# Counting edge pairs: one comparison for twelve one-hots, the carry product last, stores shared by two queues, head rows fetched in three stages

**Profiler page.** The page is one execution under the profiler, slowest core; times in us unless marked ns, Lnnn a source line. Parts: engine busy times, 40 slices in busy tenths (PEclk is TensorE's granted clock), DMA queues, the critical chain, the costliest instruction groups (busy, mean ns, idle before and its releaser), DMA issues. The chain is left out here.

```text
span 6009.0 us, 82537 instructions
## 1 busy us (share of the span) xinstructions
PE 3296.3 (55%) x20870; PEld 2502.4 (42%) x20873; DVE 3518.1 (59%) x13221; ACT 1113.5 (19%) x3332; POOL 3439.9 (57%) x4313
## 2 busy tenths in 40 slices
PE   2000210004665886466628978978977878853443
PEld 1000010002544674355525545645656777752333
DVE  8000731019997998577767347347367878864443
ACT  0000000004775111011100000000005666620000
POOL 4777267754877876477701732722724657606775
PEclk9999655557987555555558978978989999975555
DMA  7000000003766774344427748757823556602222
GB/s 313 3 3 3 26 16 15 3 14 100 208 201 212 225 219 136 86 101 102 87 35 156 178 107 163 186 104 153 193 54 103 157 141 166 155 25 53 53 52 46
DMA packets 953259, 653.91 MB, mean 109 GB/s; under 512 B 602162, under 2 KB 850620, under 8 KB 948924
## 3 DMA queue, kind: packets, MB, share of 16 engines
q1 hardware_dynamic: 827324, 407.77, 26.7%
q0 software_dynamic: 125568, 241.94, 15.8%
HBM read 440.85 MB, written 208.61 MB: 108 GB/s over the span
## 5 line engine op out<-in xcount | busy, mean ns | idle before, releaser
L288 POOL DMA_INDIRECT recordsS<-sortS_rS,sortS_addrS x416 | 439.0, 1055 | 252.4 <-issue 124.3
L896 POOL DMA_INDIRECT fild_g<-table,fild_ring x416 | 395.5, 951 | 270.7 <-ACT fild_ring L910 144.3
L896 POOL DMA_INDIRECT gatBp_g<-table_head,gatBp_ring x416 | 415.0, 998 | 224.1 <-issue 123.7
L288 POOL DMA_INDIRECT recordsD<-sortD_rD,sortD_addrD x392 | 401.2, 1023 | 183.3 <-issue 119.1
L960 PE MATMUL fild_ps<-fild_g,fild_oh 128*128 128x128 f32 x832 | 213.2, 438 | 349.2 <-DMA fild_g<-table,fild_ring 208.3
L846 PE MATMUL pairs_p_b<-pairs_blk,pairs_oh 128*128 128x256 f16 x1024 | 274.4, 297 | 173.2 <-ACT pairs_blk L869 108.0
L164 POOL DMA_INDIRECT gcn0e_held_source<-in_edge_attr,recD x172 | 168.8, 981 | 317.7 <-POOLq L86 265.6
L960 PEld LDWEIGHTS fild_ps<-fild_g,fild_oh 128*128 128x128 f32 x832 | 185.2, 327 | 377.1 <-DVE fild_oh L1011 257.5
L164 POOL DMA_INDIRECT gcn2e_held_source<-in_edge_attr,indexS x172 | 168.8, 982 | 246.7 <-POOLq L86 194.7
L869 ACT CAST pairs_blk<-pairs_p_b 128x512 f16<-128x512 f32 x512 | 282.4, 587 | 126.7 <-DMA pairs<-pairs_blk 79.7
L1023 DVE TENSOR_TENSOR fil_agg<-fil_agg,fild_ps 128x128 f32 x416 | 119.5, 287 | 294.5 <-PE fild_ps L960 249.1
(11 more groups left out here) (713 smaller groups left out, 10524.7 us busy)
## 6 DMA issues: line engine op xcount, KB each, us to landing
gcnw_strip<-pairs SPq DMA_DIRECT2D x150, 800.0 KB, 6.4
pairs<-pairs_blk SPq DMA_DIRECT2D x768, 64.0 KB
pairs<-sortD_blank SPq DMA_DIRECT2D x27, 1600.0 KB, 38.3
gatAp_g<-head_rows SPq DMA_DIRECT2D x104, 272.0 KB, 2.8
gatAp_rowb<-loc SPq DMA_DIRECT2D x104, 256.0 KB, 3.8
gatBp_rowb<-loc SPq DMA_DIRECT2D x104, 256.0 KB, 3.3
attD_g<-attrD SPq DMA_DIRECT2D x104, 256.0 KB, 4.1
attS_g<-attrS SPq DMA_DIRECT2D x104, 256.0 KB, 4.2
```

The source lines that it names most:

```text
L288: pool.indirect_dma_start(self.rec_dram, bass.IndirectOffsetOnAxis(ap=self.addr[:, c:c + 1], axis=0), self.r[:, c, :], None, bounds_check= ...
L896: pool.indirect_dma_start(rows(u, k), None, table, bass.IndirectOffsetOnAxis(ap=ring[:, u, k:k + 1], axis=0)).then_inc(gathered[u], 16)
```

**Starting point.**

| stretch, us from the span's start | what runs | granted clock | busy us PE / DVE / ACT / POOL |
|---|---|---|---|
| 1329.9 to 1416.5 | list stage, second part; GpSimd's last instruction is at 1333.46 | | |
| 1417 to 1902 | pair counting | 0.91 | 310.10 / 463.84 / 356.30 / 384.66 |
| 1980 to 2400 | first attention pass, and what follows it | 0.50 | 334.05 / 384.00 / 54.61 / 304.07 |

**Task.**

```python
def reference(x, src, dst, edge_attr_256, edge_weight, edge_weight1, ...):
    edge_index = jnp.stack([src, dst])
    h = jnp.maximum(_layernorm(x, axis=-1), 0.0)
    x = x + _L0_gnn_ref(h, edge_index, edge_weight1, ...)   # attention, 8 heads then 1
    ...

# in the first attention layer
proj = (x @ W).reshape(N, H, F)
scores = jax.nn.leaky_relu(s_src[src] + s_trg[trg] + s_tp, 0.2)
out = jax.ops.segment_sum(proj[src] * att, trg, num_segments=N)

# in the second layer (graph convolution), three times over the same edges
agg = jax.ops.segment_sum(h[src] * enorm, dst, num_segments=n)
diff2 = (tau[src] - tau[dst]) ** 2
gg = jnp.tanh(jax.ops.segment_sum(diff2, src, num_segments=n) / out_cnt)
```

**Patch.** All keys become bfloat16 and stand doubled, next to each other, so that one `tensor_tensor` comparison per round makes all twelve one-hots of 128 columns. The first lane's "keep" matrix no longer comes from ScalarE. TensorE does the source and target products of a round first, the first of them 256 columns wide with a block of zeros behind the target one-hots, and the carry product last; each lane has a PSUM bank of its own. In three of eight rounds GpSimd stores lane 2 instead of SyncE. The groups of head rows are now fetched 16 in the list stage (three buffers), 32 in pair counting and 56 in the attention pass (before: 0, 56 and 48).

```diff
--- before.py
+++ after.py
@@ -127,9 +127,9 @@
             link(nc.gpsimd.tensor_tensor(C.after16[:], C.ones[:], C.before[:], ALU.subtract))
 
 
-FETCH = {"heads": 56, "heads late": NG - 56, "gat": 24, "source": 43, "attention": 28, "attention late": 27}
-HOLD = {"heads": 8, "heads late": 4, "gat": 4, "source": 6, "attention": 4, "attention late": 4}
-FIRST = {"heads": 0, "heads late": 56, "gat": 0, "source": 24, "attention": 153, "attention late": 181}
+FETCH = {"heads early": 16, "heads": 32, "heads late": NG - 48, "gat": 24, "source": 43, "attention": 28, "attention late": 27}
+HOLD = {"heads early": 3, "heads": 8, "heads late": 4, "gat": 4, "source": 6, "attention": 4, "attention late": 4}
+FIRST = {"heads early": 0, "heads": 16, "heads late": 48, "gat": 0, "source": 24, "attention": 153, "attention late": 181}
 LAG = 2
 
 
@@ -213,7 +213,6 @@
 NI = 1024
 LANES = 4
 NG_ITEMS = NI // LANES
-FIRST_LANE = NG_ITEMS
 PLANE = 16
 NE = 32
 STRIP = P * NT
@@ -533,7 +532,7 @@
                 sp.wait_ge(j.rec_loaded, 16)
 
 
-def list_items(nc, C, rec, key_src, key_dst, key_keep, chained, places):
+def list_items(nc, C, rec, keys, places):
 
 
 
@@ -629,10 +628,16 @@
             p_e = ph.ps("p_e", [P, 512])
             names = "chain iotas based stood picked given col_taken turned asked"
             chain, iotas, based, stood, picked, given, col_taken, turned, asked = (ph.sem(x) for x in names.split())
+            early = HeadFetch(nc, C, ph, C.head_table, "heads early")
             block = ph.block()
 
             def whole(q):
                 return p_q[q][:].rearrange("p a b -> p (a b)")
+
+            def twice(v):
+                return v.unsqueeze(2).to_broadcast([P, NI, 2])
+
+            key_src, key_dst, key_keep = (keys[:, q] for q in range(3))
 
             @block.gpsimd
             def _(pool):
@@ -646,6 +651,9 @@
                 nc.gpsimd.iota(trash[:, whole_rows:NI], [[1, NI - whole_rows]],
                                base=(KEPT_STRIPS + NI // NT) * STRIP, channel_multiplier=0,
                                allow_small_or_imprecise_dtypes=True).then_inc(iotas, 1)
+                for k in range(FETCH["heads early"]):
+                    early.step(pool, k)
+                early.finish(pool)
 
             @block.vector
             def _(dve):
@@ -675,7 +683,7 @@
                     dve.wait_ge(stood, k + 1)
 
                 dve.wait_ge(picked, 1)
-                V.ts(key_src[:], whole(0), -1.0, ALU.add)
+                V.ts(key_src, twice(whole(0)), -1.0, ALU.add)
                 V.link(nc.vector.tensor_copy(tmp2[:], whole(1)))
                 V.tt(row[:], kiota[:], whole(2), ALU.add)
                 nc.vector.memset(same[:], 0.0).then_inc(col_taken, 1)
@@ -683,7 +691,7 @@
 
                 V.stt(tmp[:], whole(0), -1.0, row[:], ALU.add, ALU.is_equal)
                 V.tt(tmp[:], tmp[:], tmp2[:], ALU.mult)
-                V.ts(key_dst[:], tmp[:], -1.0, ALU.add)
+                V.ts(key_dst, twice(tmp[:]), -1.0, ALU.add)
                 V.link(nc.vector.tensor_copy(col[:], whole(1)))
                 V.ts(valid[:], kiota[:], incl[:, 3:4], ALU.is_lt)
 
@@ -711,8 +719,7 @@
                 V.ts(seg[:], seg[:], 1.0, ALU.is_ge)
 
                 V.link(nc.vector.tensor_copy(same[:, 0:NI], tmp[:]))
-                V.link(nc.vector.tensor_copy(chained[:], same[:, 0:FIRST_LANE]))
-                V.ts(key_keep[:], same[:, 0:NI], pcol[:, 0:1], ALU.mult, -1.0, ALU.add)
+                V.ts(key_keep, twice(same[:, 0:NI]), pcol[:, 0:1], ALU.mult, -1.0, ALU.add)
                 V.ts(tmp2[:], same[:, 1:NI + 1], -1.0, ALU.mult, 1.0, ALU.add)
                 V.tt(valid[:], valid[:], tmp2[:], ALU.mult)
 
@@ -764,23 +771,38 @@
                 nc.tensor.transpose(p_e[0:1, P:2 * P], ext[:, 1:2], C.ident[:]).then_inc(turned, 1)
 
 
-def count_pairs(nc, C, a, key_src, key_dst, key_keep, chained, places):
+def count_pairs(nc, C, a, keys, places):
 
 
 
 
     OH, KB = 4, 8
     with Phase(nc, "pairs") as ph:
-        oh = ph.sb("oh", [P, OH, 3, LANES, P], BF16)
+        hots = 3 * LANES
+        oh = ph.sb("oh", [P, OH * hots + 1, P], BF16)
         blk = ph.sb("blk", [P, KB, LANES, 2 * P], F16)
-        p_b = [ph.ps(f"p_b{q}", [P, LANES, 2 * P]) for q in range(2)]
-        opened, matched, held = ph.sem("opened"), ph.sem("matched"), ph.sem("held")
+        p_b = [ph.ps(f"p_b{q}", [P, LANES, 512]) for q in range(2)]
+        opened, matched = ph.sem("opened"), ph.sem("matched")
         summed = [ph.sem(f"summed{h}") for h in range(LANES // 2)]
         kept = [ph.sem(f"kept{h}") for h in range(LANES // 2)]
         stored = [[ph.sem(f"stored{q}_{g}") for g in range(KB)] for q in range(LANES)]
         block = ph.block()
 
         heads = HeadFetch(nc, C, ph, C.head_table, "heads")
+
+        lent = LANES - 2
+        lent_rounds = (1, 4, 6)
+
+        def places_of(eng, name, lanes, g):
+            regs = [eng.alloc_register(f"{name}{q}_{g}_{k}") for q in lanes for k in range(KB)]
+            eng.load(regs, places[0:1, :].rearrange("o (q g) -> o q g", q=LANES)[:, lanes[0]:lanes[-1] + 1, g:g + KB])
+            at = [eng.snap(r, donate=True, min_val=0, max_val=(STRIPS - 1) * STRIP - 1) for r in regs]
+            return {q: at[i * KB:(i + 1) * KB] for i, q in enumerate(lanes)}
+
+        def store(eng, at, q, g):
+            eng.wait_ge(kept[q // 2], g + 1)
+            rows = C.pairs[bass.ds(at[q][g % KB], STRIP), :].rearrange("(p i) n -> p i n", p=P)[:, 0, :]
+            eng.dma_start(rows, blk[:, g % KB, q, :]).then_inc(stored[q][g % KB], 16)
 
         @block.sync
         def _(sp):
@@ -788,15 +810,10 @@
             lanes = range(LANES - 1)
             for g in range(NG_ITEMS):
                 if g % KB == 0:
-                    at = {}
-                    for q in lanes:
-                        regs = [sp.alloc_register(f"place{q}_{g}_{k}") for k in range(KB)]
-                        sp.load(regs, places[0:1, q * NG_ITEMS + g:q * NG_ITEMS + g + KB])
-                        at[q] = [sp.snap(r, donate=True, min_val=0, max_val=(STRIPS - 1) * STRIP - 1) for r in regs]
+                    at = places_of(sp, "place", lanes, g)
                 for q in lanes:
-                    sp.wait_ge(kept[q // 2], g + 1)
-                    rows = C.pairs[bass.ds(at[q][g % KB], STRIP), :].rearrange("(p i) n -> p i n", p=P)[:, 0, :]
-                    sp.dma_start(rows, blk[:, g % KB, q, :]).then_inc(stored[q][g % KB], 16)
+                    if q != lent or g % KB not in lent_rounds:
+                        store(sp, at, q, g)
             for q in lanes:
                 for g in range(KB):
                     sp.wait_ge(stored[q][g], 16 * (NG_ITEMS // KB))
@@ -804,62 +821,57 @@
         @block.gpsimd
         def _(pool):
             pool.wait_ge(C.pairs_cleared, 16 * KEPT_STRIPS)
-            q, done = LANES - 1, 0
+            last, done = LANES - 1, 0
             for g in range(NG_ITEMS):
                 if g % KB == 0:
-                    regs = [pool.alloc_register(f"place{q}_{g}_{k}") for k in range(KB)]
-                    pool.load(regs, places[0:1, q * NG_ITEMS + g:q * NG_ITEMS + g + KB])
-                    at = [pool.snap(r, donate=True, min_val=0, max_val=(STRIPS - 1) * STRIP - 1) for r in regs]
-                pool.wait_ge(kept[q // 2], g + 1)
-                rows = C.pairs[bass.ds(at[g % KB], STRIP), :].rearrange("(p i) n -> p i n", p=P)[:, 0, :]
-                pool.dma_start(rows, blk[:, g % KB, q, :]).then_inc(stored[q][g % KB], 16)
+                    at = places_of(pool, "placed", range(lent, LANES), g)
+                if g % KB in lent_rounds:
+                    store(pool, at, lent, g)
+                store(pool, at, last, g)
                 while done < (g + 1) * FETCH["heads"] // NG_ITEMS:
                     heads.step(pool, done)
                     done += 1
             heads.finish(pool)
             for g in range(KB):
-                pool.wait_ge(stored[q][g], 16 * (NG_ITEMS // KB))
+                pool.wait_ge(stored[last][g], 16 * (NG_ITEMS // KB))
 
         @block.vector
         def _(dve):
+            nc.vector.memset(oh[:, OH * hots, :], 0.0).then_inc(opened, 1)
             nc.vector.memset(blk[:, KB - 1], 0.0).then_inc(opened, 1)
+            rounds = keys[:].rearrange("p s (q g) w -> p (s q) g w", q=LANES)
+            pairs_of = C.iota16[:].rearrange("p (n w) -> p n w", w=2).unsqueeze(1)
             for g in range(NG_ITEMS):
                 if g >= OH:
                     dve.wait_ge(summed[LANES // 2 - 1], g - OH + 1)
-                for s, keys in enumerate((key_src, key_dst, key_keep)):
-                    for q in range(1 if s == 2 else 0, LANES):
-                        k = q * NG_ITEMS + g
-                        last = nc.vector.tensor_scalar(oh[:, g % OH, s, q, :], C.iota16[:], keys[:, k:k + 1], None, ALU.is_equal)
-                last.then_inc(matched, 1)
```

(50 more changed lines are left out.)

**Outcome.** Change in run time: +0.61%.

The changed kernel takes 6038.83 us (median of 4 runs, 6036.6 to 6041.7), beside 6003.59 us for the kernel before (4 runs): a ratio of 1.0061, with a 95% interval from 1.0046 to 1.0075. It is slower by 35 us. The profiled execution of it has a span of 6035.0 us, against 6009.0.

A forecast was written before the change was run, and what follows sets the result against it. SyncE's store issue was taken to bound pair counting, GpSimd's fetches the ends of the list stage and attention pass. 6005.6 - 60 + 42 + 48 = 6036 us, slower, range 6008 to 6066.

The forecast's parts named there:

- Attention pass: End of the first attention pass, set by GpSimd: eight more head groups at 6.05 us each, all on the path, +48 us.
- List stage: End of the list stage: GpSimd's 16 groups, 13 store waits of 1.9 us and a drain end near 1459, +42 us.
- Pair counting: In pair counting SyncE still bounds: 672 stores x 0.638 = 429 us instead of 489, -60 us.
- its comparison was to stay under 1.67 us a round: VectorE in pair counting: SyncE bounds if 1536 elements stay under 1.67 us; at 1.83 the gain is only about 21.
- The way to the other side: Early buffers turn without stall (+17), SyncE at 0.53 us per store (-133): about 5938 us; chance of faster 0.07.

**Why the prediction was right in its sum, and which terms it mis-sized.**

The main cause of the outcome is GpSimd's row fetching. The change put 16 groups of gathers into the list stage and eight more into the attention pass, and GpSimd ends both last: they grew by 50.3 and 44.9 us, while pair counting, where SyncE has 96 stores fewer to issue, shrank by 54.5 only. With eight late groups moved back into pair counting, and nothing else, the kernel took 6017.35 us beside 6017.06 for the kernel before; with half of the early fetch moved into pair counting it took 6016.36. Either one alone pays back the whole loss.

- **Attention pass: +48 us forecast, +44.9 measured.** GpSimd was taken to set the end of the pass, with VectorE idle for 16.1 us before the next phase, and eight groups more at 6.05 us each to lie on the path. That was right: VectorE's idle time there rose to 60.5 us, and the eight groups took 47.9 us, 6.0 each. What the sum left out is that the 24 groups of edge attributes behind them came 3.0 us faster.
- **List stage: +42 us forecast, +50.3 measured.** The mechanism was right: with three buffers and a store issued two groups late, each group from the fourth on waits for a store just issued, and VectorE stood idle for 48 us at the end of the stage. The sum came out 8 us short in two terms. From its first gather to the end of its last store GpSimd needed 124.7 us where 121.5 were forecast, as the 13 waits took 27.5 us and not 13 x 1.9 = 24.7. From there to the first instruction of pair counting it took 9.0 us where 4 were forecast, the larger miss; a store lands after 2.5 us, and what fills the rest is not shown. Storing one step sooner, which removes the waits, shortened the stage by 21 us and the kernel by 19.
- **Pair counting: -60 us forecast, -54.5 measured.** SyncE's issue was taken to bound it before and after, and it does: with the same new comparison but all 768 stores on SyncE the stage took 494.8 us, with 672 it took 452.6. Mis-sized was the price of a store. The forecast priced 96 stores at 0.638 us each, an average that holds the address loads and some long issues. These hardly shrank, and a store in a row costs 0.52 us, so that 96 fewer are worth about 50 us; the other 4 us came with the steps that hold address loads.
- **VectorE: its comparison was to stay under 1.67 us a round.** It took 0.96 us. VectorE was busy for 463.84 of the 485 us of the old pair counting, so the old comparisons nearly tied with SyncE's stores, and this saving stayed almost wholly hidden: without the lent stores the new counting is 6.8 us faster in the stage and 8.9 us in the whole kernel than the old counting with the same fetches. The lent stores brought 42 us on top. What the new order of the products is worth by itself was not measured apart from the comparison, nor were the old comparisons with lent stores; with VectorE as busy as it was, an estimate is that lending alone could have brought some 20 us.
- **The sum.** +42, +48 and -60 gave +30, and with the 6005.6 us of the kernel before 6036 us. The stretches measured +50.3, +44.9 and -54.5, in all +40.7, and the medians moved by +35.2 to 6038.83 (by +38.7 when measured again). The errors of the two larger misses, 8 and 5.5 us, have the same sign. They were made up for in part by the 3 us of the attention pass, by the unchanged rest, whose time varies by 18 us between traces, and by the median of the kernel before, which came to 6003.59 us, 2 us lower than in the sum. That the sum fell within 3 us is in part luck.
- **The way to the other side** was a time near 5938 us, if the early buffers turned without a stall and SyncE kept a pace of 0.53 us a store for the whole stage. Stores in a row do go at 0.52 us, but the address loads and long issues between them stayed, and the buffers did stall.

The 0.96 us of the comparison go with the way the keys lie. The Trainium skill, page "VectorE: DVE Perf Modes", section "Mode 2×_1P — pack two bf16 into one 32-bit read", says that two 16-bit values next to each other are taken in one read, also with two tensor inputs. The trace agrees: 959 / 1536 = 0.62 ns an element with doubled keys, beside 1.22 us / 1024 = 1.19 ns for the float32 operations of the list stage. That no copy of the keys at single width was tried leaves open how much of it the doubling brings.

**What to carry to other kernels.**

Before moving background work into another stage, look at which engine ends that stage: GpSimd had 83 us to spare in the list stage, and eight groups fit there for nothing, while sixteen held it open by 48 us; in the attention pass it had nothing to spare, and the eight groups there cost 45 us. The stage that the work leaves gains only if that engine bounded it: the old counting with 24 groups fewer became 5.5 us shorter.

With a ring of buffers, the store that frees a buffer must be issued at least one whole step before the buffer is wanted: ring size minus lag has to be two or more. Three buffers with a lag of two and two buffers with a lag of one waited about 2.1 us in every turn, three buffers with a lag of one not at all.

When two engines tie, relieving the one brings nearly nothing until the other is relieved too; here VectorE's relief alone brought 6.8 us. The price of one issue is read from issues in a row, not from an average that holds a fixed part. No run here became clearly faster than the kernel before, so whether the new counting can be turned into a gain with another split stays open.

**What the runs showed of the hardware that was not expected.**

- **Gathers slow down beside VectorE.** In the list stage 12 of the 44 gathers that GpSimd started while VectorE was at work took over 1.3 us and up to 2.1 us, most others 0.95, and the 20 after it had ended at 1417.4 us took 0.94 to 0.97. From the timeline of the changed kernel:

```profile
1402.97 1.22 DVE L1685 TENSOR_TENSOR itemsb_tmp<-itemsb_tmp 128x1024 f32<-128x1024 f32 x1
1403.25 1.78 POOL L164 DMA_INDIRECT itemsb_held_heads_early<-table_heads,recD  x1 [2.14 <-DMA head_rows<-itemsb_held_heads_early]
1404.23 1.23 DVE L1685 TENSOR_TENSOR itemsb_tmp<-itemsb_tmp,itemsb_trash 128x1024 f32<-128x1024 f32 x1
...
1411.45 1.92 POOL L164 DMA_INDIRECT itemsb_held_heads_early<-table_heads,recD  x1 [2.06 <-DMA head_rows<-itemsb_held_heads_early]
```

  In pair counting VectorE's operation went from one tensor input to two. With 32 groups of gathers and 768 stores on SyncE in both, the gathers with the old counting and with the new one are, by tile:

```profile
L168 POOL DMA_INDIRECT pairs_held_heads<-table_heads,recD x128: 940/977/1057, 1486.2 to 1952.4; - x128
```

```profile
L164 POOL DMA_INDIRECT pairs_held_heads<-table_heads,recD x128: 942/986/1692, 1483.9 to 1945.2; - x128
```

  None of 128 is above 1.1 us with the old counting, 26 are with the new one. From the kernel before to the changed one the longest went from 1.08 us to 1.72 and the median from 977 to 1003 ns.

  The Trainium skill, page "GPSIMD Engine Reference", section "1. Specifications", says that GpSimd shares its interfaces to SBUF with VectorE, and that VectorE's instructions in a two-port mode or with two inputs in SBUF contend for them. These rows agree with that, but no run took VectorE's operations away to show it.
- **Reading 24 addresses into registers in one instruction costs SyncE 1.66 us, three times as much as 8 (0.53 us).** These are the medians of 32 and of 96 loads; joining three loads into one saved nothing.
